# Graph attention with each node's self-loop joined as a third partial result

## The diff under test

The table shrinks to 1024 columns, 16 chunks, and the self-loops are neither scattered nor gathered. The 17th pass of the attention stage keeps only its expert tiles. A node that has no other edge gets its start moved to a spare row. The final stage loads each node's own row, computes the score of its self-loop, and joins it with the two other partial results.

```diff
-LG = EG // P + HG
+LG = EG // P
@@ counts
-        self.link(dve.tensor_scalar(self.k.cnt2[:], self.psC[:], 1.0, None, ALU.add))
+        self.link(dve.tensor_copy(self.k.cnt2[:], self.psC[:]))
@@ the sort
-        pool.iota(self.nodes_i[:], [[P, HG]], 0, 1).then_inc(self.iota_done, 1)
...
-    def place(self, pool, t):
-        pool.indirect_dma_start(self.k.SD, bass.IndirectOffsetOnAxis(ap=self.k.start2_i[:, t:t + 1], axis=0),
-                                self.loops[:, t, :], None).then_inc(self.placed, 16)
...
+        link(dve.tensor_scalar(self.bare[:], k.cnt2[:], 0.0, None, ALU.is_equal))
+        link(dve.tensor_scalar(self.spill[:], k.part[:], float(P * LG), None, ALU.add))
+        link(dve.tensor_scalar(self.away[:], k.start2[:], -1.0, self.spill[:, 0:1], ALU.mult, ALU.add))
+        link(dve.tensor_tensor(self.away[:], self.away[:], self.bare[:], ALU.mult))
+        link(dve.tensor_tensor(k.start2_i[:], self.away[:], k.start2[:], ALU.add))
@@ first_experts, GpSimd
             groups(pool, body)
-            for n in range(HG - NB):
-                sort.place(pool, n)
...
                 sort.pool_step(pool, *tile_slot(j, j % 2))
-                sort.place(pool, HG - NB + j)
@@ gat_edges_and_experts
-    NCK = LG // GC
+    NCK, NEX = LG // GC, (NT + TE - 1) // TE
...
             def body(t, s):
-                gather(t, s, range(GC * 3 // 4))
-                if inside(t + 1):
+                if inside(t):
+                    gather(t, s, range(GC * 3 // 4))
+                if more(t + 1):
                     power(t + 1)
-                gather(t, s, range(GC * 3 // 4, GC))
+                if inside(t):
+                    gather(t, s, range(GC * 3 // 4, GC))
...
             chunks(dve, body)
-            dve.tensor_copy(k.last2[:], d[:, 0, GC - 1:GC])
-            softmax(NCK - 1, 0)
+            dve.tensor_copy(k.last2[:], d[:, (NCK - 1) % 2, GC - 1:GC])
@@ gates_and_mix
+            sp.dma_start(r[:, 2], k.G.rearrange("(t p) f -> p t f", p=P)).then_inc(own_in, 16)
...
+            dve.wait_ge(own_in, 16)
+            link(dve.tensor_tensor(own[:], r[:, 2, :, 16:20], m[:, 2], ALU.add))
+            link(dve.scalar_tensor_tensor(out=m[:, 2], in0=own[:], scalar=0.2, in1=own[:], op0=ALU.mult, op1=ALU.max))
+            link(dve.memset(r[:, 2, :, 16:20], 1.0))
+            link(dve.tensor_tensor(own[:], m[:, 1], m[:, 2], ALU.max))
+            link(dve.tensor_scalar(bare[:], k.cnt2[:, 0:NT], 0.0, -BIG, ALU.is_equal, ALU.mult))
             dve.wait_ge(r_in, 16 * NT)
-            link(dve.tensor_tensor(Mx[:], m[:, 0], m[:, 1], ALU.max))
-            link(dve.tensor_tensor(D[:, 0], m[:, 0], Mx[:], ALU.subtract))
-            dve.tensor_tensor(D[:, 1], m[:, 1], Mx[:], ALU.subtract).then_inc(d_done, 1)
+            link(dve.tensor_tensor(m[:, 0], m[:, 0], bare[:].unsqueeze(2).to_broadcast([P, NT, HE]), ALU.add))
+            link(dve.tensor_tensor(Mx[:], m[:, 0], own[:], ALU.max))
+            for i in range(3):
+                last = dve.tensor_tensor(D[:, i], m[:, i], Mx[:], ALU.subtract)
+            last.then_inc(d_done, 1)
             dve.wait_ge(d_exp, 1)
-            for i in range(2):
+            for i in range(3):
                 link(dve.tensor_tensor(T[:, i].rearrange("p t (d h) -> p t d h", h=HE),
                                        r[:, i, :, 0:20].rearrange("p t (d h) -> p t d h", h=HE),
                                        D[:, i].unsqueeze(2).to_broadcast([P, NT, 5, HE]), ALU.mult))
             link(dve.tensor_tensor(T[:, 0], T[:, 0], T[:, 1], ALU.add))
+            link(dve.tensor_tensor(T[:, 0], T[:, 0], T[:, 2], ALU.add))
```

More of the change, by code:

```diff
@@ L1540, in __init__ @@
         self.eq, self.sel = sb("eq", [P, SB, 2 * P], BF16), sb("sel", [P, SB, HG])
-        self.loops = sb("loops", [P, HG, 2], I32)
-        self.nodes_i, self.nodes_f = sb("nodes_i", [P, HG], I32), sb("nodes_f", [P, HG])
+        self.bare, self.spill, self.away = sb("bare", [P, HG]), sb("spill", [P, 1]), sb("away", [P, HG])
         self.C_sb = sb("C_sb", [P, 2, self.Q, HG])
@@ L1549, in __init__ @@
         self.scattered = [sem("o_scattered0"), sem("o_scattered1")]
-        self.setup, self.iota_done, self.loops_done, self.placed = (
-            sem(n) for n in ("o_setup", "o_iota_done", "o_loops_done", "o_placed"))
+        self.setup, self.blank_done = sem("o_setup"), sem("o_blank_done")
         self.base_done, self.hots_done, self.r_done = sem("o_base_done"), sem("o_hots_done"), sem("o_r_done")
@@ L1561, in pool_start @@
     def pool_start(self, pool):
-        k = self.k
-        pool.iota(self.nodes_i[:], [[P, HG]], 0, 1).then_inc(self.iota_done, 1)
-        pool.memset(self.blank[:], 0).then_inc(self.iota_done, 1)
-        pool.wait_ge(self.iota_done, 2)
+        pool.memset(self.blank[:], 0).then_inc(self.blank_done, 1)
+        pool.wait_ge(self.blank_done, 1)
         for s in range(2):
             pool.dma_start(self.blank[:, s, 1:2], self.blank[:, s, 0:1]).then_inc(self.scattered[s], 16 * SB)
-        pool.wait_ge(self.loops_done, 1)
-    def place(self, pool, t):
-        pool.indirect_dma_start(self.k.SD, bass.IndirectOffsetOnAxis(ap=self.k.start2_i[:, t:t + 1], axis=0),
-                                self.loops[:, t, :], None).then_inc(self.placed, 16)
     def pool_step(self, pool, b, s):
@@ L1581, in pool_end @@
     def pool_end(self, pool):
-        pool.wait_ge(self.placed, 16 * HG)
         for s in range(2):
@@ L1590, in dve_start @@
         link.start_once()
[L1591 to L1596, removed]
+        dve.tensor_copy(self.C_sb[:, 1, self.Q - 1, :], k.start2[:]).then_inc(self.base_done, 1)
+        link(dve.tensor_scalar(self.bare[:], k.cnt2[:], 0.0, None, ALU.is_equal))
[3 more added lines that the diff above has]
+        link(dve.tensor_tensor(k.start2_i[:], self.away[:], k.start2[:], ALU.add))
         link(dve.memset(self.ahead[:, 0:P], 1.0))
@@ L2748, in gat_edges_and_experts @@
     WE = TE * P
-    NCK = LG // GC
+    NCK, NEX = LG // GC, (NT + TE - 1) // TE
+    assert NCK == NEX - 1 and NEX % 2
     with ExitStack() as c:
@@ L2781, in gat_edges_and_experts @@
         HS, YS = MH, 2 * TE
-        SD, ZD = (x.rearrange("(p i) f -> p i f", i=LG) for x in (k.SD, k.ZD))
+        SD, ZD = (x.rearrange("(p i) f -> p i f", i=LG) for x in (k.SD, k.ZD[0:P * LG, :]))
         PG = k.PG.rearrange("(p i) f -> p i f", i=LG)
@@ L2788, in chunks @@
             body(1, 1)
-            with eng.Fori(1, NCK // 2 - 1) as j:
+            with eng.Fori(1, NEX // 2 - 1) as j:
                 body(2 * j, 0)
                 body(2 * j + 1, 1)
-            for t in range(NCK - 3, NCK):
+            for t in range(NEX - 3, NEX):
                 body(t, t % 2)
@@ L2802, in inside, with more @@
             return not isinstance(i, int) or i < NCK
+        def more(t):
+            return not isinstance(t, int) or t < NEX
         @block.sync
@@ L2814, in _ @@
             for h in range(HE):
-                sp.dma_start(k.ZD.rearrange("(p i) f -> p (i f)", i=LG)[:, h * LG:(h + 1) * LG], zeros[:]).then_inc(zero_st, 16)
+                sp.dma_start(k.ZD[0:P * LG, :].rearrange("(p i) f -> p (i f)", i=LG)[:, h * LG:(h + 1) * LG], zeros[:]).then_inc(zero_st, 16)
             def load_x(t, s):
@@ L2848, in _ @@
             chunks(sp, body)
-            keep_p(NCK - 1, 0)
             for s in range(2):
@@ L3018, in _ @@
             chunks(act, body)
-            exps(NCK - 1)
         @block.tensor
@@ L3059, in gates_and_mix @@
         sem = semaphores(nc, c, before="h_")
-        r = sb("r", [P, 2, NT, R])
+        r = sb("r", [P, 3, NT, R])
         Mx = sb("Mx", [P, NT, HE])
-        D = sb("D", [P, 2, NT, HE])
-        T = sb("T", [P, 2, NT, 5 * HE])
+        D = sb("D", [P, 3, NT, HE])
+        T = sb("T", [P, 3, NT, 5 * HE])
+        own, bare = sb("own", [P, NT, HE]), sb("bare", [P, NT])
         rz = sb("rz", [P, NT, HE])
@@ L3080, in gates_and_mix @@
         quads = [range(4 * q, min(4 * q + 4, NT)) for q in range((NT + 3) // 4)]
-        v_in, r_in, step, d_done, d_exp, var_done, rstd_done, x_done, x_exp = (sem(n) for n in (
-            "v_in", "r_in", "step", "d_done", "d_exp", "var_done", "rstd_done", "x_done", "x_exp"))
+        v_in, own_in, r_in, step, d_done, d_exp, var_done, rstd_done, x_done, x_exp = (sem(n) for n in (
+            "v_in", "own_in", "r_in", "step", "d_done", "d_exp", "var_done", "rstd_done", "x_done", "x_exp"))
         block = c.enter_context(nc.Block())
@@ L3176, in _ @@
             link(dve.tensor_tensor(r[:, 1, :, 20:24], r[:, 1, :, 20:24], none[:].unsqueeze(2).to_broadcast([P, NT, HE]), ALU.add))
-            dve.wait_ge(r_in, 16 * NT)
-            m = r[:, :, :, 20:24]
-            link(dve.tensor_tensor(Mx[:], m[:, 0], m[:, 1], ALU.max))
-            link(dve.tensor_tensor(D[:, 0], m[:, 0], Mx[:], ALU.subtract))
-            dve.tensor_tensor(D[:, 1], m[:, 1], Mx[:], ALU.subtract).then_inc(d_done, 1)
+            m = r[:, :, :, 20:24]
```

(9 more changed lines are left out.)

## The computation

```python
loops = jnp.arange(M)
src = jnp.concatenate([edge_index[0], loops])
dst = jnp.concatenate([edge_index[1], loops])
e = leaky_relu(a_src[src] + a_dst[dst], 0.2)
e_max = segment_max(e, dst)
ee = exp(e - e_max[dst])
denom = segment_sum(ee, dst)
alpha = ee / (denom[dst] + 1e-16)
agg = segment_sum(h[src] * alpha[:, :, None], dst)   # then layer norm, top 2 of 4, softmax: the gates
for ei in range(4):
    out = out + gate[ei] * (gelu(x @ W1[ei] + b1[ei]) @ W2[ei] + b2[ei])
```

## The kernel as it stood

| what | before |
|---|---|
| time, median of 3 (range) | 11689.41 us (11685.45 to 11692.63) |
| span of the profiled execution | 11525.6 us |
| busy: PE, DVE, ACT, POOL | 7080.4, 4671.1, 3053.2, 5829.5 us |
| gathers of the attention stage (L2869) | 1088 of 950 ns, first at 9224.7, last at 11196.6 us |
| scatters of the edges (L1578) | 1024 of 1050 ns, 4283.4 to 6261.2 us |
| scatters of the self-loops (L1572) | 64 of 979 ns, 5200.9 to 6248.5 us |

### Its profile

How to read it: one execution, slowest core, us unless ns; L and a number is a source line. 1 busy time by engine, 2 the same in 40 slices (tenths; PEclk the granted TensorE clock), 3 DMA queues, 4 the chain that set the end, 5 groups by cost and what they waited for, 6 DMA issues and landing times. The chain is left out here.

```text
span 11525.6 us, 128623 instructions
## 1 busy us (share of the span) xinstructions
PE 7080.4 (61%) x28206; PEld 5254.5 (46%) x28207; DVE 4671.1 (41%) x10764; ACT 3053.2 (26%) x7326; POOL 5829.5 (51%) x6292
## 2 busy tenths in 40 slices
PE   6757777777777877775777455554444624344342
PEld 3345555555555676665765234333333413223231
DVE  6755566656565565554555111111111302111125
ACT  2244444444444311111111133332222201011010
POOL 1145455545554206666664466666666354545541
PEclk9889999989999987767787666666666767677675
DMA  3255555555555332224444333333223311111114
GB/s 99 85 189 165 161 163 166 163 160 164 162 164 163 117 111 68 66 66 130 140 137 123 91 103 103 104 98 88 85 86 88 97 24 35 29 30 32 29 31 145
DMA packets 656102, 1227.40 MB, mean 106 GB/s; under 512 B 164894, under 2 KB 408018, under 8 KB 655797
## 3 DMA queue, kind: packets, MB, share of 16 engines
q0 software_dynamic: 300272, 718.30, 22.8%
q1 hardware_dynamic: 328103, 467.66, 12.9%
q10 hardware_dynamic: 27580, 39.79, 0.9%
HBM read 1088.28 MB, written 145.05 MB: 107 GB/s over the span
## 5 line engine op out<-in xcount | busy, mean ns | idle before, releaser
L928 POOL DMA_INDIRECT e_kv<-KV,e_idx x1712 | 1622.4, 948 | 987.2 <-issue 483.2
L2454 POOL DMA_INDIRECT s_x<-XN,s_idx x1712 | 1621.5, 947 | 590.0 <-issue 521.6
L1578 POOL DMA_INDIRECT SD<-o_pay,o_pos x1024 | 1074.7, 1050 | 688.7 <-DVEq L45 300.6
L2512 PE MATMUL s_psA<-s_x,s_oh 128*128 128x257 f32 x1712 | 697.8, 497 | 874.7 <-DVE NS L2549 623.3
L2869 POOL DMA_INDIRECT t_g<-G,t_idx x1088 | 1033.5, 950 | 333.7 <-issue 333.7
L2549 DVE TENSOR_TENSOR NS<-s_psA,NS 128x257 f32 x856 | 364.8, 426 | 2021.6 <-DMA hold<-T3D 1309.3
L3047 PE MATMUL t_psY<-t_w,t_H 128*128 128x256 f32 x1600 | 451.5, 450 | 1069.3 <-issue 608.3
L1033 PE MATMUL e_psQ<-QA,e_oht 128*128 x3424 | 890.6, 406 | 194.6 <-issue 178.1
L3047 PEld LDWEIGHTS t_psY<-t_w,t_H 128*128 128x128 f32 x1600 | 363.7, 231 | 1161.0 <-issue 909.7
L2512 PEld LDWEIGHTS s_psA<-s_x,s_oh 128*128 128x128 f32 x1712 | 390.1, 244 | 1072.5 <-issue 991.3
L1053 PE MATMUL e_psA<-QA,ident 128*128 x1712 | 645.1, 463 | 361.3 <-ACT QA L968 220.8
(11 more groups left out here) (588 smaller groups left out, 12730.9 us busy)
## 6 DMA issues: line engine op xcount, KB each, us to landing
o_dbf<-DBF SPq DMA_DIRECT2D x128, 512.0 KB
f_w<-in_L_ffn_Wd_dram SPq DMA_DIRECT2D x57, 1024.0 KB
e_relb<-REL SPq DMA_DIRECT2D x107, 512.0 KB
o_dlo<-DLO SPq DMA_DIRECT2D x128, 256.0 KB
e_kv<-KV,e_idx POOLq DMA_INDIRECT x1712
s_x<-XN,s_idx POOLq DMA_INDIRECT x1712
YD<-t_y ACTq DMA_DIRECT2D x50, 512.0 KB
h_yt<-YD SPq DMA_DIRECT2D x10, 2560.0 KB
```

Source lines behind the costliest of these rows:

```text
L928: pool.indirect_dma_start(kv[:, s, t, :], None, k.KV, bass.IndirectOffsetOnAxis(ap=idx[:, s, t:t + 1], axis=0)).then_inc(kv_in[s][g], 16)
L1578: pool.indirect_dma_start(self.k.SD, bass.IndirectOffsetOnAxis(ap=self.pos[:, s, j:j + 1], axis=0), self.pay[:, s, j, :], None).then_inc(s ...
L2454: pool.indirect_dma_start(x[:, s, t, 0:C], None, k.XN2, bass.IndirectOffsetOnAxis(ap=idx[:, s, t:t + 1], axis=0)).then_inc(x_in[s], 16)
L2512: pe.matmul(psA[:, u % 4, 0:C + 1], oh[:, o, 2 * u, :], x[:, s, 2 * u, :], start=True, stop=False)
```

## A guess before measuring

The prediction took the attention stage's edge side, GpSimd gathers holding VectorE's copies, as the bound. 11689 − 96 (attention) − 5 (scatters) + 5 (final stage) = 11593 us, likeliest 11592, range 11565 to 11615 us in 8 cases of 10.

## Measured

Run time went down by 1.6%.

The changed kernel took 11507.51 us (median of 4, 11502.04 to 11535.88) against 11691.02 us for the kernel before; the ratio of the two is 0.9838, 95% interval 0.9818 to 0.9859, so 184 us less. Timed once more, the changed kernel had 11525.73 us and a ratio of 0.985 (0.983 to 0.9871). The later runs were made on three chips, so their times are compared by the ratio to the kernel before on the same chip.

A forecast was written before the change was run, and what follows sets the result against it.

The forecast's parts named there:

- Attention stage, forecast 96 us less: Graph attention stage of 17 chunks: 80 us from chunk 16's gathers and another 16 us from its softmax, 96 us less.
- 64 gathers fewer: Attention stage: without chunk 16's gathers the last gather ends 64 × 1.257 = 80 us earlier, and the copies follow.
- a second softmax: End of attention stage: it goes, so joining begins some 5 us after the last copy starts, not 21; 16 us less.
- The distance from the last gather to the last copy: Attention stage: the last copy of expert outputs comes 57 us behind the last gather, and this was kept.
- Seven scatters in front of the token scatters: Expert stage before the attention stage: removing these may give up to 9 us, of which 5 were counted.
- The 57 scatters in the tiles: Expert stage's tile loop: GpSimd waits 4.00 us a tile for VectorE, so removing these was counted as nothing.
- Final stage, forecast 5 us more: Final stage: third partial result adds one product, one sum and five or six small operations, about 5 us on the path.
- The prediction's case for a slower kernel: Stores hold expert tiles, only 16 us gained; final stage's 31.30 us stall doubles, plus 5 us: near 11709 us; slower 0.02.
- The starting point: Whole kernel: the sum starts from 11689 us for the kernel before.

## Looking back

### Why the prediction was right on one half of the change and wrong on the other

The main cause of the measured 184 us is twofold. Taking the last 64 gathers out of the attention stage is worth about 88 us, and taking the scatters of self-loops out of the expert stage, 57 of the 64 in its tiles, about 77 us. Each was put back alone, into a buffer or table that nothing reads, and cost that much, with some 35 us to either side: the ratios to the kernel before were 0.9925 and 0.9916, against 0.985 without either. In the profiles of the two stages it is 90 and 87 us. The first was forecast, the second was not.

**Attention stage, forecast 96 us less: right in sum.** The forecast held that the copies of the expert outputs are stuck until the gathers run out, so that 64 gathers fewer bring the end of the stage 80 us forward, and that a second softmax behind them saves 16 us. The stage went from 2116 to 2030 us in one pair of profiles and from 2139 to 2040 us in another, 86 and 99 us. The distance from the last gather to the last copy was held constant at 57 us and is 58.5 us; the joining begins 4.6 us behind the last copy, where 5 us were said. With 64 gathers put back, which nothing needs, the stage was 90 us longer again. That leaves 9 us for the second softmax, where 16 us were forecast beside 80 us for the gathers; but the stage took 2030 to 2050 us in the profiles without the gathers, so the split is not known to 10 us.

The gathers do not hold the copies through their data. In that run a copy which waits for a matmul result alone started 24 us after TensorE's last matmul before it had ended, and the copies behind the next two came 12 us after the last gather.

**Seven scatters in front of the token scatters, forecast up to 9 us, counted 5: wrong, it was nothing.** The token scatters begin at 5210.5 us in the kernel before and the positions they need are cast at 5209.2 us; in the changed kernel it is 5314.1 and 5313.1 us. So the seven had run in the shade of VectorE's chain, and of their 9 us some 0.3 us were in the way. The term was worth 5 us and does not explain the miss.

**The 57 scatters in the tiles, forecast 0 us: wrong, and this step carries the miss.** The prediction took the 4.00 us that GpSimd waits in each tile for VectorE as slack. The period fell from 17.27 to 15.97 us, by 1.3 us, and 57 times that is 74 us; the stage fell from 1022 to 939 us. In a loop in which two engines wait for each other, a wait is not slack only for being there. VectorE waits as well: its selection of ranks starts after an idle time of 5.47 us in the tile shown here, and only 2.48 us later in the median can GpSimd's next burst begin.

VectorE's timeline in the changed kernel, in the same tile as GpSimd's above:

```profile
5814.09 0.49 DVE L2001 SCALAR_TENSOR_TENSOR f_xo<-f_xo,f_xs 128x256 f32<-128x256 f32 x1
...
5820.05 0.69 DVE L1624 TENSOR_TENSOR o_sel<-o_oh_hi,o_psR 128x512 f32<-128x512 bf16 x1 [5.47 <-remote]
...
5822.03 0.16 DVE L1630 TENSOR_TENSOR o_pos<-o_prior,o_rank 128x8 int32<-128x8 f32 x1
```

The last scatter of edges started at 5816.12 us, and VectorE goes on 3.93 us behind it. With the scatters put back it goes on later by what the burst is longer: the median distance from the start of the last 8-byte scatter to VectorE's next start is 4.12 us, in the changed kernel 3.92 us.

**What of a scatter costs.** It is neither its share of GpSimd's time nor its bytes, taken alone. A memset of 1.02 us at its place left the tile stage at 940 us, the same 128 writes issued by SyncE left it at 940 us, and as a plain transfer by GpSimd they made 945 us. As an indirect transfer they made 1026 us behind the eight others and 1021 us among them. A memset ahead of seven scatters made 969 us, but it also drew out VectorE's own work by 1.2 us a tile, so that run does not price GpSimd's time. What is shown is that one more indirect transfer in each tile, last or second, makes the period 1.3 to 1.5 us longer, and that nothing else tried behind the last scatter does by more than 0.1 us.

Why this holds the loop was not settled, but the traces narrow it. VectorE waits there, by the program, for a matmul result and not for a transfer. In the tile shown the last of these matmuls ended at 5817.72 us, 2.3 us before VectorE went on; in the median tile it was 3.3 us, and with the scatters put back 4.9 us. ScalarE is let go late as well, in the same tile 0.21 us before VectorE, although TensorE had ended the matmuls that it needs at 5814.88 us:

```profile
5811.15 3.73 PE L2113 MATMUL f_psH<-f_xT,f_w 128*128 128x128 f32 x32
5817.50 0.22 PE L1688 MATMUL o_psR<-o_C_sb,o_oht 128*128 128x64 f32 x1 [0.77 <-issue]
5819.84 1.14 ACT L2054 ACTIVATE f_H<-f_psH,f_b 128x128 f32<-128x128 f32 x4 [4.68 <-remote]
```

So it is no matter of VectorE alone, and the work of TensorE was done, as far as the profile tells. The profile calls the releaser remote, which names nothing. The row of an indirect transfer does not tell either: its 0.97 us are the same with and without a tenth transfer in the tile, and the 1.3 to 1.5 us that one costs the loop are more than they show. By the Trainium skill's page "Perfetto Trace Analysis", section "DMA Instruction — SWDGE (GPSIMD)", the profiler's end of such an instruction is that of the generation of descriptors and not that of the movement of data. No run here shows when the data had landed.

TensorE's clock goes along with this and was not separated from it. In the tile stage the mean granted clock, between its two levels of 1.2 and 2.4 GHz, was 0.79 of full speed before and 0.83 after, and 0.79 with the scatter put at the front. Whether the shorter tiles brought the faster clock or the faster clock shortened the tiles is open; no run held one of the two fixed. The clock alone does not give the length, though: at 0.80 the stage took 1026 us with the scatters put back and 969 us with the memset ahead of seven scatters.

The stretch from the changed kernel's tile stage and from that of the kernel before (second profiles; busy us of each engine with instructions, then granted clock, share of DMA, GB/s):

```profile
5381.00:6320.00 939.00, 734.00 (x4364) 639.92 (x4364) 491.81 (x1652) 163.88 (x570) 539.46 (x522) 0.83 0.49 144
```

```profile
5400.00:6422.00 1022.00, 773.33 (x4366) 692.54 (x4366) 490.98 (x1649) 175.19 (x571) 597.46 (x579) 0.79 0.45 133
```

**Final stage, forecast 5 us more: right.** It went from 217.4 to 222.0 us and from 221.3 to 226.6 us. The three products take 3.67 us in place of 2.43 us, and there are two sums of 1.20 us. The prediction's case for a slower kernel had the longest stall of this stage doubled by the longer program; it was 27.82 us in place of 31.30 us.

**The starting point.** The sum was laid on timed runs of 11689 us and its durations were read from a profile with a span of 11525.6 us. That did no harm to the differences, but the tile stage was 1002 us in that profile and 1022 us in the second one.

### What to carry to other kernels

Where two engines hand work to each other in a loop, work it out as a ring: take away one item on paper and ask what lets the other engine go earlier or later, before a wait is booked as slack. The cheap test is to lengthen the waiting engine's work by a known amount at the very place: if the wait gives way the time was free, and if it stays the period moves. Test it with the same kind of instruction, since a memset of about the same length answered no and an indirect transfer answered yes.

### What the runs showed of the hardware

An indirect transfer of 128 rows of 8 bytes cost the loop 1.3 to 1.5 us, while GpSimd waited 3 to 4.5 us in each pass; the same bytes as a plain transfer of GpSimd's, with 0.57 us in its row, cost 0.1 us. In that loop VectorE and ScalarE were let go a median of 3.3 and 5.7 us after TensorE had ended the matmuls that they wait for (ScalarE in the 47 of 56 tiles in which it goes on with VectorE). While a long run of indirect gathers was under way, copies by VectorE out of PSUM stood idle for 29.46 and 44.14 us, the first of them for 24 us after TensorE's last matmul had ended. A memset of 1.02 us by GpSimd beside VectorE's work made a small copy of VectorE's take 918 ns in the mean in place of 172 ns; where VectorE stood idle the memset cost nothing. The edge stage took 3308 us in one profile and 3426 us in another of one and the same kernel, more than either half of this change is worth.
